# Fewer, larger groups of small matmuls between the products: the content product in groups of four parts, inverse transforms in front of forward transforms

### Which function is being tuned?

```python
def attn(x, W_in, b_in, k0, k1, gamma, beta, W_out, b_out):
    xn = layernorm(x, gamma, beta)
    proj = (xn @ W_in + b_in).reshape(B, T, 3, D)           # v, x1, x2; T = 2048, D = 1024
    y = transpose(proj[:, :, 0, :], (0, 2, 1))
    for i, kern in enumerate((k0, k1)):                     # two long convolutions with 128 taps
        xi = transpose(proj[:, :, i + 1, :], (0, 2, 1))
        y = fft_conv(y, kern, T) * xi
    return x + (transpose(y, (0, 2, 1)) @ W_out + b_out)

def ffn(x, ...):                                            # H = 2048, M = 64, E = 8, K = 2
    spikes = sigmoid(x @ enc_W + enc_b)                     # "enc": [2048, 1024] @ [1024, 2048]
    cont = spikes @ s2c_W + s2c_b                           # the content product: 2048 -> 64
    logits = tanh(cont @ rW1 + rb1) @ rW2 + rb2
    gates = top2 of softmax(logits), normalized
    h = relu(einsum("nm,emh->enh", cont, We1) + be1)
    out = einsum("enm,ne->nm", einsum("enh,ehm->enm", h, We2) + be2, gates)
    decoded = sigmoid(sigmoid(out @ c2s_W + c2s_b) @ dec_W + dec_b)
    return layernorm(decoded, ln_g, ln_b)

x = x + layernorm(attn(layernorm(x)))
x = x + layernorm(ffn(layernorm(x)))
```

### What was edited?

Two changes in the order of TensorE's work; no matmul is added or removed. (1) `s2c` of the 16 content parts is no longer called one by one, two slots behind each sigmoid, but in groups of four, two slots behind the last sigmoid of the group. The fourth group falls behind the encoder's last slot and goes into the tail, which is issued behind the first projection product; in the last stage it is split in two pairs. (2) For a >= 1, the inverse transform of units 0 to 9 moves from slot `at_[u + 2] - 1` to slot `at_[u + 2]`, where `pieces` lists it directly in front of the forward transform of unit u + 2. The spill, carry, gate and turn of those units are placed relative to the inverse and move one slot with it.

```diff
--- before.py
+++ after.py
@@ -149,6 +149,18 @@
     return order
 
 
+def content_calls(f, last):
+
+    order, calls = spikes_of(f), []
+    slots = spike_slots(f)
+    for k in range(0, 16, 4):
+        if last and k == 12:
+            calls += [(slots[13] + 2, order[12:14]), (slots[15] + 2, order[14:])]
+        else:
+            calls.append((slots[k + 3] + 2, order[k:k + 4]))
+    return calls
+
+
 def plain_out():
 
     out = [(g, i, j, 0) for i in range(2) for g in range(2) for j in range(2)]
@@ -175,7 +187,7 @@
 
     at_ = unit_slots(first)
     ends = ({UNITS - 2: 49, UNITS - 1: 51} if first else {UNITS - 2: 60, UNITS - 1: 63})
-    back = [at_[u + 2] - 1 for u in range(UNITS - 2)] + [ends[UNITS - 2], ends[UNITS - 1]]
+    back = [at_[u + 2] - (1 if first or u >= 10 else 0) for u in range(UNITS - 2)] + [ends[UNITS - 2], ends[UNITS - 1]]
     out = []
     for u in range(UNITS):
         if at_[u] + 1 == slot:
@@ -996,7 +1008,7 @@
         for p in range(-1, NQ):
             f, a = p, p + 1
             if f >= 0:
-                ready = 0
+                calls = content_calls(f, a == NQ)
                 for n, (g, pr) in enumerate(enc_order(f)):
                     waits = ()
                     if f == 0 and n < 4:
@@ -1031,14 +1043,14 @@
                     if f == 0 and n == 3:
                         turn_xf(0, 2)
                         turn_xf(0, 3)
-                    if n >= 3:
-                        while ready < len(spikes_of(f)) and spike_slots(f)[ready] + 2 <= n:
-                            s2c(f, *spikes_of(f)[ready])
-                            ready += 1
+                    for slot, group in calls:
+                        if slot == n:
+                            for q in group:
+                                s2c(f, *q)
                     for what, t in after_slot(f, n):
                         if a < NQ and what in ("turn0", "turn1"):
                             turn_xn(a, t, int(what[4]))
-                tail = spikes_of(f)[ready:]
+                tail = [q for slot, group in calls for q in group if slot >= len(enc_order(f))]
             if a == 0:
                 for h in range(2):
                     for n, (i, s, j, th) in enumerate(plain_slots()):
```

### What does the profiler show before the change?

How to read it: one execution, slowest core, us unless ns; L and a number is a source line. 1 busy time by engine, 2 the same in 40 slices (tenths; PEclk the granted TensorE clock), 3 DMA queues, 4 the chain that set the end, 5 groups by cost and what they waited for, 6 DMA issues and landing times.

```text
span 2326.4 us, 31903 instructions; the slowest of 8 cores (2280.5 to 2326.4 us)
## 1 busy us (share of the span) xinstructions
PE 2221.9 (96%) x11256; PEld 1619.3 (70%) x11256; DVE 887.3 (38%) x1554; ACT 505.3 (22%) x807; POOL 1004.6 (43%) x736
## 2 busy tenths in 40 slices
PE   6999998999999999999999999999999999999995
PEld 5776776777752788778773678878773478873384
DVE  3566533125563341234564241233556341121005
ACT  2000023310025220430005330341004430134500
POOL 2787743137985140234778140132779222121031
PEclk9988898889999999999999999999999999999997
DMA  7644598677634565564543555554442565452343
GB/s 205 177 143 121 158 284 292 201 222 250 215 107 141 172 193 178 162 158 150 154 127 111 161 178 195 154 163 146 151 137 53 169 198 176 150 163 69 95 145 64
DMA packets 253644, 377.40 MB, mean 162 GB/s; under 512 B 54288, under 2 KB 197136, under 8 KB 253488
## 3 DMA queue, kind: packets, MB, share of 16 engines
q1 hardware_dynamic: 228256, 340.37, 47.9%
q10 hardware_dynamic: 22928, 26.59, 3.5%
q0 software_dynamic: 2304, 8.39, 2.2%
HBM read 318.61 MB, written 56.69 MB: 161 GB/s over the span
## 4 chain that ended last, share of the span: by engine, by line
PE 85%; DVE 3%; ACT 3%; POOLq 2%; issue 2%; POOL 2%; DMA 2%; SPq 1%; DVEq 1%; ACTq 0%
PE pb L750 40%; PE pb L745 15%; PE pb L771 6%; PE pb L920 6%; PE pb L934 5%; PE pb L887 3%; PE pb L870 3%; PE pb L824 1%; PE pb L952 1%; PE pb L784 1%; POOLq L1887 1%; ACT s_u L1612 1%; PE pb L802 1%; DMA zcar<-s_cv 1%; PE pb L896 1%
## 5 line engine op out<-in xcount | busy, mean ns | idle before, releaser
L750 PE MATMUL pb<-s_ring,s_m 128*128 128x256 f32 x3744 | 843.4, 384 | 6.3 <-DVE s_abc L1188 6.3
L750 PEld LDWEIGHTS pb<-s_ring,s_m 128*128 128x128 f32 x3744 | 707.6, 191 | 134.2 <-issue 41.1
L745 PE MATMUL pb<-s_r,s_ring 128*128 128x256 f32 x1792 | 420.8, 394 | 10.2 <-ACT s_abc L1634 4.1
L745 PEld LDWEIGHTS pb<-s_r,s_ring 128*128 128x128 f32 x1792 | 347.4, 197 | 75.1 <-issue 27.3
L1886 POOL TENSOR_TENSOR s_st<-s_st,s_half 128x1 f32<-128x1 f32 (+1 forms) x72 | 52.6, 730 | 659.7 <-DVE s_st L1225 659.7
L1898 POOL TENSOR_TENSOR s_cv<-s_cv 128x512 f32<-128x512 f32 x128 | 169.5, 1324 | 215.6 <-DVE s_cv L1285 215.6
L1284 DVE TENSOR_TENSOR s_cv<-pb,s_ksp 128x512 f32<-128x512 f32 x256 | 174.4, 681 | 90.1 <-PE pb L870 77.3
L1661 ACT ACTIVATE s_hb<-pb,s_vec 128x512 f32<-128x512 f32 x256 | 162.0, 684 | 199.9 <-PE pb L920 171.3
L771 PE MATMUL pb<-s_ring,s_m 128*128 128x256 f32 x768 | 197.2, 418 | 1.0 <-ACT s_m L1620 1.0
L771 PEld LDWEIGHTS pb<-s_ring,s_m 128*128 128x128 f32 x768 | 157.7, 210 | 39.9 <-issue 16.1
L1285 DVE TENSOR_TENSOR s_cv<-pb,s_ksp 128x512 f32<-128x512 f32 x256 | 173.7, 678 | 0.0
(11 more groups left out here) (161 smaller groups left out, 1902.1 us busy)
## 6 DMA issues: line engine op xcount, KB each, us to landing
s_ring<-tw SPq DMA_DIRECT2D x224, 512.0 KB, 3.9
s_ring<-L_attn_W_in SPq DMA_DIRECT2D x78, 512.0 KB, 5.8
s_ring<-L_ffn_enc_W SPq DMA_DIRECT2D x48, 512.0 KB, 3.9
s_ring<-L_ffn_dec_W SPq DMA_DIRECT2D x48, 512.0 KB, 4.0
s_ring<-L_attn_W_out SPq DMA_DIRECT2D x34, 512.0 KB, 9.5
s_ring<-L_ffn_We SPq DMA_DIRECT2D x32, 512.0 KB, 4.2
s_cv<-x SPq DMA_DIRECT2D x28, 512.0 KB, 8.0
tw<-s_m SPq DMA_DIRECT2D x24, 512.0 KB, 5.4
```

The costliest lines, as they stand in the source:

```text
L745: mm = pe.matmul(bank[:, c * 256:(c + 1) * 256], w[:, kc * 256 + c * 128:kc * 256 + c * 128 + 128], a[:, ka * 256:(ka + 1) * 256], start=f ...
L750: mm = pe.matmul(bank[:, c * 256:(c + 1) * 256], a[:, ka * 256 + c * 128:ka * 256 + c * 128 + 128], w[:, kc * 256:(kc + 1) * 256], start=f ...
```

### How fast was the old version?

| | |
|---|---|
| time, median of 3 runs | 2309.63 us (2306.56 to 2312.69) |
| time of the profiled execution | 2327.91 us |
| span of its slowest core, the one profiled | 2326.4 us |
| spans of the eight cores | 2280.5 us (mean granted clock 0.989) to 2326.4 us (0.964) |
| TensorE busy, matmul | 2221.9 us, 96% |
| TensorE busy, weight load | 1619.3 us, 70% |
| VectorE busy | 887.3 us, 38% |
| ScalarE busy | 505.3 us, 22% |
| GpSimd busy | 1004.6 us, 43% |
| chain that ended last | TensorE 85%, VectorE 3%, ScalarE 3% |

### Did it help?

Run time went down by 0.8%.

The changed kernel took 2299.87 us (median of 20 runs) beside 2312.57 us for the kernel before in the same series, 12.7 us less. Both medians contain executions in which a die ran at a lower clock; without these the changed kernel's median is 2292.4 us, and the ratio of the two kernels is 0.992, 95% interval 0.9899 to 0.9941: faster by 18 us of 2309.63 (14 to 23 us).

What follows compares the result with a forecast made beforehand. TensorE, busy 96% of the span, was taken as the bound. Content product 13 us plus inverse transforms 11 us, less about 3 us of losses, gave net 21 us: 2289 us, range 2276 to 2304 us.

Steps and rivals of the forecast that it cites:

- The inverse transforms: Inverse joined to forward transform in thirty pairs: 0.36 us saved on TensorE per pair, 11 us in all.
- 0.16 us in the block and 0.20 us in the product ahead: What each separate inverse was said to cost TensorE: 0.16 us in its own block, 0.20 us in the preceding product.
- The content product: Content calls grouped in encoder stages: 0.34 us saved per call joining another, 11 or 10 insertions less a stage, 13 us.
- A call beside a transpose: About four of 11 removed insertions per stage stand where a transpose breaks the stream anyway; given 0.2 us each.
- The losses: Delayed first projection evictions and two transposes a stage waiting longer for ScalarE: about 3 us in all against the gain.
- transposes that wait longer for ScalarE's normalized rows: Two transposes a stage already wait for ScalarE and will wait longer; part of about 3 us.
- a delay by four calls in the tail instead of two: Four content calls in the tail delay the projection's first evictions by 0.9 us; part of about 3 us.
- room at a busy share of 38%: VectorE gets gate and multiplication in one slot, but was said to have room at 38%.
- The clock as the way to the other side: A denser stream losing 0.015 of granted clock pays 27 us and ends at 2316 us; slower was given 0.06.

### Why was the prediction right?

**The main cause.** TensorE is the bottleneck, busy for 96% of the span, and it paid 0.28 to 0.36 us whenever a small group of matmuls in 64-wide or quadrant tiles stood alone between full-array products. The change joins such groups: 43 fewer of the content product, 30 fewer of the transforms. Read at one and the same granted clock, the cores' spans got 20.6 us shorter. What costs is the change of the array's tile shape, not the group. With a full-array matmul of 0.22 us put between each of the 30 inverse and forward transforms, a pair took 0.58 us longer; with quadrant matmuls of the same length it took 0.22 us longer. The difference of 0.36 us is, to 0.01 us, what three slots lost in the changed kernel (12.80 to 12.45 us), and it came out in the span: the two kernels differed by 11.0 us at equal clock, 30 times 0.36 is 10.8. Transposes between two products, a small group in the full array's own shape, cost nothing beyond their array time of 0.44 us. The traces also show where the time goes: between groups of one shape the next weights are loaded about 0.2 us ahead of their first matmul, and where the shape changes only together with it, so that this matmul starts 0.31 us behind the last one and not 0.22 us.

The Trainium skill's "TensorEngine Tiling (Array Packing)", in its section Key Properties, says that changing the tiling mode, not just the tile, drains TensorE. The traces agree, and 0.36 us is what leaving the full array and coming back cost here.

**The inverse transforms, forecast at 11 us (30 pairs at 0.36 us).** Right in price and count. Moved alone they gave 11.6 us at equal clock. The forecast took the 0.36 us a pair apart into 0.16 us in the block and 0.20 us in the product ahead. That split is only bookkeeping of start times; the sum is what holds. That the total agrees so well is in part luck: with the inverses moved alone TensorE waited 2.5 us more for VectorE's evictions, for which the forecast took nothing off, and 1 us less for GpSimd; 2.6 us of the 11.6 us have no account.

**The content product, forecast at 13 us before losses (0.34 us for a call that joins another).** Right in kind. The 43 groups went, and a four-call group takes 1.88 us, which 0.58 + 3 x 0.44 = 1.90 us had given. A call beside a transpose was given 0.2 us; the trace shows 0.28 us (product, call and transposes 3.55 + 0.58 + 0.49 us before, product and transposes 3.46 + 0.44 us after, less the 0.44 us that the call takes in a group), which makes the term 14 us. Grouped alone it gave 9.5 us at equal clock. The difference is for the most part waits: 3.2 us more for normalized rows and 2.3 us more for the first sums, 2.0 us less for sigmoids.

**The losses, forecast at 3 us in all.** Near in sum, wrong in part: all of TensorE's waits together were 83.4 us before (mean of two cores) and 88.1 us after (six cores, all at clock 0.984 or more), 4.7 us more. Foreseen and there: transposes that wait longer for ScalarE's normalized rows, 5.7 to 8.9 us in all. Foreseen and not there: a delay by four calls in the tail instead of two; VectorE did wait longer for the content product (8.2 to 10.1 us in three stages), but TensorE got no new wait from it: its only wait for ScalarE's copy of that product, 0.8 us, stands in the last stage, before as after. Not foreseen: in the first encoder stage, with the content product grouped alone, TensorE waits about 2.3 us more for VectorE's sums, in the mean of two cores a side; the content product's own wait for sigmoids fell from 2.6 to 0.6 us, as a part issued later has its sigmoid ready; and VectorE, which was said to have room at a busy share of 38%, did delay one eviction in the stage where GpSimd also forms sums of weights. There a product waited 1.9 to 5.0 us, by core, instead of 1.2 us; with the content product grouped alone it did not wait longer (1.3 us at most). The order of VectorE's queue made the eviction late, not its load. This is the timeline of VectorE ahead of that product and then of GpSimd, core 4 of the changed kernel:

```profile
548.40 0.76 DVE L1306 TENSOR_TENSOR s_m<-pb,s_m 128x256 f32<-128x256 f32 x2 [2.80 <-PE pb L899]
554.42 0.69 DVE L1296 TENSOR_TENSOR s_cv<-pb,s_ksp 128x512 f32<-128x512 f32 x1 [5.26 <-POOL s_cv L1911]
...
556.82 0.68 DVE L1200 TENSOR_TENSOR s_abc<-pb,s_bias 128x512 f32<-128x512 f32 x1
```

```profile
547.03 2.35 POOL L1889 TENSOR_TENSOR s_g<-s_g,s_hb 128x1024 f32<-128x1024 f32 x1 [0.16 <-issue]
549.52 2.35 POOL L1892 TENSOR_TENSOR s_hb<-s_hb,s_g 128x1024 f32<-128x1024 f32 x1
```

VectorE stood idle for 5.26 us up to 554.42 us, waiting for GpSimd ahead of a multiplication, and the eviction (L1200) that TensorE needed stood behind it. GpSimd was at the weight sums (L1889, L1892) from 547.0 to 551.9 us and only then came to the combination that VectorE waited for.

**The sum.** Forecast were 21 us and a time of 2289 us. At equal clock it was 20.6 us, by the ratio of 0.992 18 us (14 to 23), and the median of all runs was 2299.87 us, inside the range that was given. The single changes make 9.5 + 11.6 = 21.1 us, so within the scatter neither takes anything from the other. That 21 us was met so closely is partly errors that cancel: a content term 1 us too low against losses 1.7 us too low.

**The clock as the way to the other side.** Its price was right: 18 us per 0.01 was read off two cores, 17.5 us is the slope over several hundred. That a denser stream loses clock is neither shown nor excluded. Mean clocks were lower than before's by 0.0013 to 0.0036 in all five kernels, which is 2 to 6 us, and on one chip the kernel with the fewest separate groups had the lowest; but on the other chip the difference is within the scatter, and the same kernel differed by 0.007 from chip to chip. The loss of 0.015 that would have turned the result around did not happen.

### What carries over to other kernels?

Where full-array matmuls bound the kernel, count the places where the stream changes its tile shape and back, not the small matmuls: each pair of changes cost 0.36 us here, while more matmuls of the neighbour's shape cost only their array time. Put small groups of tiled matmuls next to each other, above all a unit's inverse next to another unit's forward transform, and let accumulating parts wait until four are ready if buffers allow. Then look at what TensorE now reaches too early, and at what stands in front of the eviction that it needs in the queue of an engine with plenty of idle time.

### What did the hardware show beside that?

The granted clock splits a die. Stretches of the changed kernel's profiled execution, 320 to 340 us and 380 to 420 us, first core 5, then core 6, both of the second die (us, busy time and instructions of TensorE, its weight loads, VectorE, ScalarE, GpSimd, then granted clock, DMA share and GB/s):

```profile
320.00:340.00 20.00, 18.62 (x76) 15.86 (x76) 4.71 (x12) 3.89 (x6) 9.78 (x6) 0.81 1.01 334
380.00:420.00 40.00, 40.00 (x165) 32.92 (x164) 5.38 (x12) 10.94 (x24) 0.89 (x2) 0.81 0.70 224
```

```profile
320.00:340.00 20.00, 17.80 (x84) 15.34 (x83) 10.56 (x24) 5.43 (x5) 8.45 (x10) 1.00 1.03 369
380.00:420.00 40.00, 39.82 (x200) 33.97 (x199) 4.43 (x10) 15.18 (x34) 10.22 (x6) 1.00 0.77 242
```

Cores 4 and 5 stood at 0.81, between the two levels of 1.2 and 2.4 GHz, while cores 6 and 7 of the same die had 1.00, the upper level, with TensorE as busy as theirs; ahead of its drop, from 280 to 300 us, core 4 was busy for 19.06 of 20 us at 0.92. Cores 4 and 5 get through 165 matmul records in 40 us and core 6 through 200. Between 200 and 500 us core 4 had 0.92, 0.77 and 0.91 of the clock in the three hundreds of us and core 6 had 0.96, 0.97 and 1.00; in every other hundred the two agree within 0.02. That is a loss of some 33 us of clock, and core 4 ended 32 us behind core 6 (cores 4 and 5 at 2292.1 and 2290.4 us, cores 6 and 7 at 2259.7 and 2266.1 us), more than this change is worth. The Trainium skill's "TensorE: Matmul & The Clock Gate", in the section Seeing it yourself, describes a limit that takes a whole die to 13/16 of the clock once three of its cores run dense matmuls; 0.81 agrees with that figure, but two of the die's four busy cores did not have it in these stretches, and here the measurement decides.
